# Linear interpolation as ramps on second differences, in place of two-sided hats on values

## Time and profile before

| | before |
|---|---|
| time, median of 3 runs (lowest to highest) | 981.69 us (981.14 to 984.47) |
| profiled execution, span | 979.1 us |
| TensorE matmuls busy | 846.7 us (86%) |
| VectorE busy | 697.8 us (71%) |
| ScalarE busy | 529.5 us (54%) |
| GpSimd busy | 304.3 us (31%) |
| sampling of a quad, from one `clear_att` of its second half to that of the next quad's | 25.70 us |
| output projection (L1238), four instructions on the chain | 1.06 us |
| layer norm sums (L1369), one; ends (L1688), one; addition to x (L1678), one | 413 ns; 674 ns; 686 ns |

### The profile page before, as it was taken

How to read it: one execution, slowest core, us unless ns; L and a number is a source line. 1 busy time by engine, 2 the same in 40 slices (tenths; PEclk the granted TensorE clock), 3 DMA queues, 4 the chain that set the end, 5 groups by cost and what they waited for, 6 DMA issues and landing times.

```text
span 979.1 us, 13076 instructions
## 1 busy us (share of the span) xinstructions
PE 846.7 (86%) x4559; PEld 544.5 (56%) x4559; DVE 697.8 (71%) x1256; ACT 529.5 (54%) x1004; POOL 304.3 (31%) x236
## 2 busy tenths in 40 slices
PE   3999989699999999989999888799998997008998
PEld 3776766578677887434444444444443443006887
DVE  2466677866766577679879999767765998895333
ACT  1444443555333566677666777133336995983432
POOL 2100000466311122578868888310002331000000
PEclk9999999899999999999989999989998999558999
DMA  8800000010000000000000000000001435830111
GB/s 286 273 1 1 1 1 1 0 55 1 1 1 12 1 1 1 1 1 1 2 1 1 2 1 2 1 0 1 0 1 43 172 150 192 354 120 21 44 54 55
DMA packets 23448, 45.44 MB, mean 46 GB/s; under 512 B 2323, under 2 KB 18646, under 8 KB 22230
## 3 DMA queue, kind: packets, MB, share of 16 engines
q1 hardware_dynamic: 21776, 43.08, 12.3%
q10 hardware_dynamic: 1606, 1.52, 0.5%
HBM read 27.80 MB, written 16.78 MB: 46 GB/s over the span
## 4 chain that ended last, share of the span: by engine, by line
PE 64%; DVE 13%; ACT 9%; POOL 7%; issue 4%; DMA 1%; ACTq 1%; DVEq 0%; SPq 0%; POOLq 0%
PE pair L1307 9%; PE pair L1354 8%; PE pair L985 5%; PE pair L1223 5%; POOL hat L608 4%; PE pair L1238 4%; PE pair L1093 3%; PE pair L1120 3%; PE pair L989 3%; DVE wide L1812 3%; PE pair L1199 2%; PE pair L1030 2%; PE pair L1122 2%; ACT upq L917 2%; ACT g2q L923 2%
## 5 line engine op out<-in xcount | busy, mean ns | idle before, releaser
L608 POOL TENSOR_TENSOR hat<-hat 128x1024 f32<-128x1024 f32 x62 | 145.4, 2360 | 38.1 <-DVE hat L1663 38.0
L1332 PE MATMUL pair<-xqs,wuT 128*128 128x512 f32 x192 | 85.5, 606 | 4.8 <-ACT up_stage L873 4.8
L1307 PE MATMUL pair<-xqs,wgT 128*128 128x512 f32 x192 | 84.5, 597 | 0.0
L1354 PE MATMUL pair<-wdT,hid 128*128 128x256 f32 x384 | 83.1, 379 | 0.3 <-DVE hid L1860 0.3
L525 POOL TENSOR_TENSOR rstd<-lnt,half 128x8 f32<-128x8 f32 (+2 forms) x15 | 26.5, 1767 | 170.0 <-DVE lnt L1398 170.0
L1354 PEld LDWEIGHTS pair<-wdT,hid 128*128 128x128 f32 x384 | 72.9, 190 | 11.0 <-DVE hid L1860 1.2
L1207 PE MATMUL pair<-rows,sel 32*128 32x512 bf16 x256 | 68.3, 395 | 9.9 <-ACT down_a L828 2.9
L1223 PE MATMUL pair<-hat,vz 128*32 128x128 f32 x1056 | 71.6, 282 | 2.8 <-DVE hat L1663 1.6
L1223 PEld LDWEIGHTS pair<-hat,vz 128*32 128x32 f32 x1056 | 53.8, 112 | 25.7 <-issue 23.3
L1332 PEld LDWEIGHTS pair<-xqs,wuT 128*128 128x128 f32 x192 | 37.2, 195 | 51.8 <-issue 51.8
L985 PE MATMUL pair<-wT,ft_sb 128*128 128x256 f32 x256 | 64.4, 395 | 0.0
(11 more groups left out here) (223 smaller groups left out, 1931.0 us busy)
## 6 DMA issues: line engine op xcount, KB each, us to landing
up_far<-up_stage SPq DMA_DIRECT2D x24, 512.0 KB, 2.6
ups<-up_far SPq DMA_DIRECT2D x8, 1536.0 KB, 6.8
x_sb<-in_x_dram SPq DMA_DIRECT2D x8, 512.0 KB, 7.8
c_sb<-in_ctx_dram SPq DMA_DIRECT2D x8, 512.0 KB, 8.2
out_dram<-x_sb SPq DMA_DIRECT2D x16, 256.0 KB, 2.1
four<-in_c_four_dram SPq DMA_DIRECT2D x1, 1280.0 KB, 6.3
deq<-in_L_ffn_w_gate_dram SPq DMA_DIRECT2D x1, 768.0 KB, 6.9
deq<-in_L_ffn_w_up_dram SPq DMA_DIRECT2D x1, 768.0 KB, 8.6
```

Source lines behind the costliest of these rows:

```text
L608: nc.gpsimd.tensor_tensor(hat[:, n % RING, :], hat[:, (n - 2) % RING, :], hat[:, n % RING, :], ALU.add).then_inc(summed, 1)
L1307: last = mm(bank[2 + oc][:], wgT[:, c, oc * 128:(oc + 1) * 128], xqs[:, s, c, :], start=(c == 0), stop=(c == DC - 1))
L1332: last = mm(bank[2 + oc], wuT[:, c, oc * 128:(oc + 1) * 128], xqs[:, t % 2, c, :], start=(c == 0), stop=(c == DC - 1))
L1354: last = mm(bank[s][:, 0:D], hid[:, s, ic, :], wdT[:, ic, :], start=(ic == 0), stop=(ic == IC - 1))
```

```diff
+            def curve_chunk(k):                                   # GpSimd, ticks S4+2, +5, ... +23
+                s = k % 2
+                pool.wait_ge(load_curve[s], 16 * 6 * (k // 2 + 1))
+                here, left, right = (ctx3[:, s, j] for j in range(3))     # 128 x 512 each
+                nc.gpsimd.tensor_tensor(left, left, here, ALU.subtract).then_inc(curved, 1)
+                to = curve[:, k * CB:(k + 1) * CB, :]
+                nc.gpsimd.tensor_tensor(to, right, here, ALU.subtract).then_inc(curved, 1)
+                pool.wait_ge(curved, 3 * k + 2)
+                nc.gpsimd.tensor_tensor(to, to, left, ALU.add).then_inc(curved, 1)
...
-            def sum_points(k):
-                n = last_of_sum(k)
-                pool.wait_ge(hat_done, n + 1)
-                nc.gpsimd.tensor_tensor(hat[:, n % RING, :], hat[:, (n - 2) % RING, :], hat[:, n % RING, :], ALU.add).then_inc(summed, 1)
+            def sum_points(u):
+                pool.wait_ge(hat_done, 2 * u + 2)
+                nc.gpsimd.tensor_tensor(ramp(4 * u + 2), ramp(4 * u), ramp(4 * u + 2), ALU.add).then_inc(summed, 1)
...
             def keep_v(b, s):
                 act.wait_ge(mm3_done, b + 1)
-                nc.scalar.activation(v_sb[:, at(b), :]..., bank[2 + s][:, 0:D], ACT.Copy).then_inc(v_kept, 1)
+                if s == 0:
+                    for u in range(2):
+                        for r in range(2):
+                            last = nc.scalar.activation(heads(v_sb[r * JH:(r + 1) * JH, b + u, :]),
+                                                        heads(bank[2][u * JH:(u + 1) * JH, 0:D]), ACT.Copy)
+                    last.then_inc(v_kept, 1)
...
-            def sample_act(n):
-                for i in range(2):
-                    act.wait_ge(down_mm, 2 * n + i + 1)
-                    if n >= 3:
-                        act.wait_ge(hat_done, n - 2)
-                    nc.scalar.activation(down[n % 3][:, i, :], bank[6 + i], ACT.Relu).then_inc(down_done, 1)
+            def relu(k):
+                n = 2 * k
+                act.wait_ge(side_mm, n + 1)
+                if k >= RING:
+                    act.wait_ge(taken if k % 2 else summed, (k - RING) // 2 + 1)
+                nc.scalar.activation(ramp(n), sides_of(n)[:].rearrange("p i t -> p (i t)"), ACT.Relu).then_inc(relu_done, 1)
...
             def turn3(b, s):
-                for i, src in enumerate((xn[:, b % 4, :], c_sb[:, b, :])):
+                if s == 0:
+                    for c in range(DC):
+                        nc.tensor.transpose(bank[0][:, D + c * 128:D + (c + 1) * 128], curve[:, b // 2, c * 128:(c + 1) * 128], IDN)
+                for c in range(DC):
+                    last = nc.tensor.transpose(bank[s][:, c * 128:(c + 1) * 128], xn[:, b % 4, c * 128:(c + 1) * 128], IDN)
...
+            def sides(n):
+                if n >= 3:
+                    pe.wait_ge(relu_done if n % 2 else hat_done, (n - 3) // 2 + 1)
+                q, c, a = block_of(n // NP)
+                for i in range(2):
+                    half = slice(i * 64, (i + 1) * 64)
+                    last = mm(sides_of(n)[:, i, :], sel[half, n % NP, :], rows[half, q, c * 2 + a, :], start=True, stop=True)
+                last.then_inc(side_mm, 1)
...
             def sample_pe(n):
                 q, t = n // TURN, n % TURN
-                up_sides(n)
-                if n + 1 < PAIRS:
-                    down_sides(n + 1)
-                if t in (4, 13):
-                    clear_att(q, t // 8)
-                if n >= 5 and n % 2 == 1:
-                    take((n - 5) // 2)
+                sides(n)
+                if t == 8:
+                    clear_att(q, 0)
+                if q and t == 0:
+                    clear_att(q - 1, 1)
+                if n >= 9 and n % 4 == 1:
+                    take((n - 9) // 4)
...
-            def sample_dve(n):
-                dve.wait_ge(up_mm, n + 1)
-                dve.wait_ge(down_done, 2 * n + 2)
-                V.scalar_tensor_tensor(hat[:, n % RING, :], pair[n % 2][:]..., 0.0, down[n % 3][:]..., ALU.max, ALU.min).then_inc(hat_done, 1)
+            def sample_dve(k):
+                n = 2 * k + 1
+                dve.wait_ge(side_mm, n + 1)
+                dve.wait_ge(relu_done, k + 1)
+                V.scalar_tensor_tensor(ramp(n), sides_of(n)[:]..., 0.0, ramp(n), ALU.max, ALU.add).then_inc(hat_done, 1)
```

More of the change, by code:

```diff
@@ L44 @@
 PAIRS = NQ * TURN
+UNITS = PAIRS // NP
 RING = 8
-SUMS = PAIRS // 2
+SUMMED = UNITS - 2
 JH = L // 2
+MID = L - JH // 2
+CHUNKS = 8
+CB = B // 2 // CHUNKS
+EDGES = 2
 LN_EPS = 1e-5
@@ L59 @@
 FOLD_TICKS = [48, 50, 52, 54, 57, 59]
+CHUNK_TICKS = [S4 + 2 + 3 * k for k in range(CHUNKS)]
+EDGE_TICK = S4 + 6
+V63_TICKS = [S4 + 9 + 2 * q for q in range(NQ)]
 GW_TICKS = list(range(S4 + 6, S4 + 24, 2))
@@ L63 @@
 HALVES = 2 * NQ
-NS = 11
+NS = 9
 UPS = 3 * NQ
@@ L98, in constants @@
     four = four.reshape(5, DC, 128, D).transpose(2, 0, 1, 3).astype(np.float32)
-    small = np.zeros((3, 2, 128), np.float32)
+    small = np.zeros((3, 4, 128), np.float32)
     small[:, 0, 0] = L
     small[:, 1, :] = 1
-    sel = np.zeros((4, STRIPE, 2, 2, 2, JH), np.float32)
-    j = L - JH + np.arange(JH)
-    for part in range(3):
[L109 to L119, removed]
+    small[:, 2, [JH - 1, 2 * JH - 1]] = -1
+    small[:, 3, QUAD * H:] = 1
+    sel = np.zeros((2, 2, STRIPE, NP, 2, JH), np.float32)
+    k = L - JH + np.arange(JH) - MID
+    sign = np.where(k < 0, 1, -1)
+    for part in range(3):
+        for p in range(NP):
+            for r in range(2):
+                row = part * SIDES + p
+                sel[:, r, row, p, r] = -sign
+                sel[:, r, row + NP, p, r] = sign * k
+    sel = sel.reshape(128, NP, 128)
+    mask = np.zeros((EDGES, QUAD, H, D + QUAD), np.float32)
     for h in range(H):
-        mask[:, h, h * DH:(h + 1) * DH] = 1
+        mask[:, :, h, h * DH:(h + 1) * DH] = 1
     for b in range(QUAD):
-        mask[b, :, D + b] = 1
-    mask = mask.reshape(QUAD * H, D + QUAD)
+        mask[:, b, :, D + b] = 1
+    mask = mask.reshape(EDGES * QUAD * H, D + QUAD)
     col = np.zeros((128, 129), np.float32)
@@ L188, in build @@
     cr = ctx_in.rearrange("b l d -> l b d")
+    cu = ctx_in.rearrange("(n u) l d -> u l n d", u=2)
     outr = out.rearrange("b l d -> l b d")
@@ L245, in build @@
         ffn.close()
-        small_f = sb("small_f", [3, 2, 128])
-        small = sb("small", [3, 2, 128], BF16)
-        dc3, ones3 = small[:, 0, :], small[:, 1, :]
+        small_f = sb("small_f", [3, 4, 128])
+        small = sb("small", [3, 4, 128], BF16)
+        dc3, ones3, last3, seam3 = (small[:, k, :] for k in range(4))
         idn16 = sb("idn16", [128, 128], BF16)
-        mask = sb("mask", [QUAD * H, D + QUAD])
+        mask = sb("mask", [EDGES * QUAD * H, D + QUAD])
         col = sb("col", [128, 129])
@@ L256, in build @@
         after0 = ExitStack()
[L257 to L262, removed]
+        parts = sb("parts", [128, 2, SG * H, STRIPE], BF16, after0)
         after0.close()
+        attT_place = ExitStack()
+        attT = sb("attT", [128, 2, DC, QUAD * L], F32, attT_place)
+        attT_place.close()
         wT = sb("wT", [128, 4, DC, D])
@@ L442, in turned_parts, with block_of, sides_of, ramp @@
             return parts[:, g % 2].rearrange("p (b n h) s -> p b n (h s)", b=SG, n=SLOTS)
[L444 to L452, removed]
+        def block_of(u):
+            return u // 4, u // 2 % 2, u % 2
+        def sides_of(n):
+            return pair[(0, 1, 3)[n % 3]]
+        def ramp(n):
+            return hat[:, n // 2 % RING, :]
+        def project_slots(q):
+            return (7, 11, 15, 19) if q < NQ - 2 else (7, 8, 10, 11)
+        def add_slots(q):
+            return (13, 21) if q < NQ - 2 else (9, 13)
         def group_at(t, tick):
@@ L490, in _, with load_chunk @@
             sp.dma_start(four[:], c_four).then_inc(load_f, 16)
+            sp.wait_ge(stage_clear, 1)
+            def load_chunk(k):
+                if k >= 2:
+                    sp.wait_ge(curved, 3 * (k - 1))
+                for u in range(2):
+                    at_u = slice(u * JH, (u + 1) * JH)
+                    n = slice(k * CB, (k + 1) * CB)
+                    sp.dma_start(ctx3[at_u, k % 2, 0], cu[u, L - JH:, n, :]).then_inc(load_curve[k % 2], 16)
+                    sp.dma_start(ctx3[at_u, k % 2, 1], cu[u, L - JH - 1:L - 1, n, :]).then_inc(load_curve[k % 2], 16)
+                    sp.dma_start(ctx3[u * JH:(u + 1) * JH - 1, k % 2, 2], cu[u, L - JH + 1:, n, :]).then_inc(load_curve[k % 2], 16)
+            for k in range(2):
+                load_chunk(k)
+            sp.wait_ge(fold_copied, 3)
+            for e in range(EDGES):
+                sp.dma_start(seam[e * B:(e + 1) * B, :], ctx_in[:, MID, :]).then_inc(load_seam, 16)
+            sp.dma_start(seam_low[0:B, :], ctx_in[:, MID - 1, :]).then_inc(load_seam, 16)
+            for k in range(2, CHUNKS):
+                load_chunk(k)
```

(151 more changed lines are left out.)

216 lines of the change are left out of this document (92 added, 124 removed).

## The result

The changed kernel takes 933.17 us (932.53 to 933.78, four runs) against 981.41 us for the kernel before on the same chip: ratio 0.9503, 95% interval 0.9464 to 0.9542. It is 48 us faster. The profiled execution has a span of 931.9 us against 979.1 us.

What follows compares the result with a forecast made beforehand. VectorE and TensorE, near 16 us each and tied by the ring of three PSUM pairs, were to bound a quad at 17.7 us. Gains of 64 + 13 - 4 = 73 us gave 909 us, range 886 to 934.

Steps and rivals of the forecast that it cites:

- No engine is saturated: Sampling before the change: a quad of sixteen tiles takes 25.70 us, handed over between TensorE, VectorE's hats and GpSimd's sums.
- the prediction's own sum for VectorE: VectorE in a quad before the change: 19.5 us of hats; 5.7 us of additions, sums and ends appear in the halved quad.
- The price of a halved quad: Sampling after the change: 17.7 us a quad, 8 us less, so 64 us over eight quads.
- The terms by engine: Work per halved quad: VectorE 15.4 us, ScalarE under 11, TensorE 14 to 17, GpSimd's sums halved.
- the ring of three PSUM pairs: Sampling: hat, side product, relu, next hat but one, 1.22 + 0.39 + 1.1 us for two steps, ties VectorE and TensorE.
- The lower clock: TensorE, waits between halved pieces: takes cost 1.85 not 1.00 us, quads 26 to 31, kernel about 990; slower had chance 0.02.
- The stage of values and weights: Ahead of sampling: half the value products and context transpositions go, 20 us in all, of which 13 us is counted.
- 5 more at the old place of the edge products: Edge products leave their old place, which saves 5 us there.
- the 20 forecast: TensorE ahead of sampling loses half the value products and context transpositions, some 0.6 us per batch element, 20 us.
- the next limit: ScalarE's four small copies per pair, with rows and parts, should then limit, so 13 us is counted.
- The edge products ahead: Edge products at earlier ticks, where TensorE is full, cost about 9 us.
- GpSimd's passes for the differences: GpSimd's 24 passes for differences fall where it is idle; no time was counted for them.

## Why the prediction was right in its direction and high in its gain

The measured 933.2 us lies at the upper end of the forecast range of 886 to 934 us, 0.8 us inside it; the likeliest time, 909 us, was 24 us too low. The forecast gain was 73 us, the one between the profiles 47. Of the 26 us between them the values' stage and the turn to sampling make 16, sampling 7 and the edge products 3.

**The main cause: sampling, where the work of every engine was about halved.** It took 57 us less, more than the whole difference of 48. No single engine accounts for it. With half of each hat taken from the kernel before, that kernel went from 979.9 to 976.7 us only, and a quad stayed at 25.6 us: VectorE alone was not the limit. With the side products and takes done twice in the changed kernel it took 956.5 us, half of the gain gone, and TensorE was full at 22.4 us per quad: its halved products were needed. The rest is argued from busy times and not from a run of its own. In a quad of the kernel before, VectorE was busy for 23.6 us, TensorE for 22.9 and GpSimd for 21.7, and the changed kernel takes 20.2 us for a regular quad and 18.9 us on average, less than any of the three; so each of them had to lose work. A second pass of VectorE per hat pass in the changed kernel gave 1002.5 us, but it also delayed the addition to x, ran against GpSimd's sums and came with a lower clock, so it does not size VectorE's part. GpSimd's halved sums were not tested by themselves.

**"No engine is saturated" before, and the chain hands over between TensorE, hats and sums: right for the chain.** In a quad from 561.5 to 587.2 us it goes through a hat, three of GpSimd's sums (7.0 us) and then TensorE's takes, projections and side products. But TensorE was busy for 22.95 and VectorE for 23.62 of 25.70 us, so each had little to spare, and the prediction's own sum for VectorE, 19.5 + 5.7 = 25.2 us, said as much. The hats were not what counted: cut in half, they moved the quad by 0.13 us, and its chain then ran over TensorE and ScalarE's falling sides, without GpSimd.

**The price of a halved quad, 17.7 us: too low for most quads.** The terms by engine were right (VectorE 14.3 us per quad against 15.4 forecast, TensorE 15.6 against 14 to 17). Between 457.5 and 558.5 us a quad took 20.2 us; with the quicker first and last quads the average is 18.9. The step that failed is the loop. The prediction took the ring of three PSUM pairs for it, with projections "in the way". By its own terms that ring is 1.22 + 0.39 + 1.1 = 2.7 us for two hats, 10.8 us for the eight of a quad, so it could not tie engines of 16 us, and the 17.7 was an allowance on top of them; that it came near the average is in part luck. The loop that ran goes over the addition to x: the next half of the output projection writes the bank that this addition reads, it stood two tiles behind it in the order, and TensorE waited 1.51 us in each half of a quad. With these slots of the projection and of the addition moved apart, and nothing else, a quad took 15.7 us and the kernel 907.7 us: the ring does not bind there at all.

**The lower clock, named only as the way to a slower kernel: it came in part.** The granted clock was 0.84 in five of nine halves in a row and 1.00 in the others; a half took 10.9 instead of 9.3 us. That is up to 1.6 us per half, and the sum had nothing for it. In the kernel with the projection and the addition moved apart, where the wait is gone, the clock was 1.00 from 430 to 540 us.

**The stage of values and weights, 13 us less, and 5 more at the old place of the edge products: wrong by size, and the largest miss.** The stage lost 3.1 us, and the turn from there to sampling, where the edge products had stood, took 1.0 us more, at a granted clock of 0.79 instead of 1.00. TensorE did lose work in the stage, 13.7 us (82.5 us busy before, 68.8 after) and not the 20 forecast. But ScalarE has a serial piece of four value copies (1.12 us), offsets (0.33), parts (0.53), rows and context copies between two value products, and TensorE waits for its end. The prediction named these copies as the next limit, but took only 7 us off its 20 for them. With three of the four left out the stage took 69.9 us instead of 80.0, which is 13 us less than before: the 13 us are what comes when the copies hardly limit, and with them 3 are left.

**The edge products ahead, 9 us: close, plus one thing unseen.** Eight of them at 1.27 us stand in the chain of the Fourier feed-forward, 10.2 us of the 12.2 that it grew by. Most of the other 2 us is at the first of them: the seam rows are transposed (0.33 us), and ScalarE copies them into four blocks (2.19 us from 267.96 us) ahead of its normal copy, for which TensorE waits 1.2 us.

**"GpSimd's passes for the differences fall where it is idle": right for the time, by luck.** Together with two passes that clear values they stretched VectorE's normalisations from 408 to 845 ns on average in the Fourier feed-forward, yet VectorE was off the chain there. When the two clearing passes were made 7 us longer together, VectorE was on the chain, and the stage took 9 us more.

## What to carry to other kernels

Halving the work of every engine in a loop does not halve the loop: look which wait is left, and whether the reader of a single buffer stands right ahead of its next writer in program order. Here a shift of one or two slots was worth 25 us, half as much as the whole rewriting. When a stage's limit is lifted, book only the gain down to the next engine's serial piece, counted from the instruction that it waits for to the one that waits for it, and not by its busy share: ScalarE was two thirds busy in the value stage and paced it.

## What the runs showed of the hardware

VectorE's tensor_scalar between places in SBUF waited for the end of the GpSimd clearing pass that it met. In the changed kernel two passes that clear values (64x4096, 3.54 us each) held two normalisations:

```profile
299.93 7.13 POOL L626 MEMSET v_sb<- 64x4096 f32 x2
300.31 0.42 DVE L1456 BATCH_NORM_STATS2 stats<-x_sb 128x6 f32<-128x256 f32 x1
300.64 2.97 DVE L1496 TENSOR_SCALAR xn<-x_sb,rstd,nmr 128x256 f32<-128x256 f32 x1
...
304.19 3.02 DVE L1496 TENSOR_SCALAR xn<-x_sb,rstd,nmr 128x256 f32<-128x256 f32 x1
...
307.79 0.39 DVE L1496 TENSOR_SCALAR xn<-x_sb,rstd,nmr 128x256 f32<-128x256 f32 x1
```

The same instruction takes 0.39 us once the memset is over; a normalisation sum and an addition with one input from PSUM take 0.41 to 0.42 us beside it, undisturbed. With passes of twice the length it lasted 6.4 us. The Trainium skill, page "SBUF — State Buffer", section "Who interferes with whom", says that tensor_scalar can enter a mode that takes the port pair VectorE shares with GpSimd, for a whole instruction, and that the one that comes second is fully blocked; this case's trace agrees, with 2.97 and 6.38 us against 0.39.

The same section says that a VectorE instruction with two inputs in SBUF contends with a GpSimd instruction that reads SBUF, and that one with at most one such input does not, outside those modes. The runs agree: the hats and the ramp pass (one input in PSUM) took 1.22 us beside sums of 2.35 us, while an added pass with both inputs in SBUF, 1.22 us by itself, took up to 2.24 us and stretched the sums to 3.26 us.

The granted clock of TensorE fell to 0.84 in five of nine turns of a regular loop that left it idle for 1.51 us in each; those turns took 10.9 us and the others 9.3. In the loop that left it idle for 0.04 of 7.84 us it stayed at 1.00.
